# Exchanging the two key axes of the attention weights in the write of the second exponential

### Which function is being tuned?

```python
scores = jnp.einsum('bhlfc,bhmgc->bhlfmg', q, k) / jnp.sqrt(jnp.float32(c))
a = jax.nn.softmax(scores, axis=4)      # over m, 64 keys
a = jax.nn.softmax(a, axis=5)           # over g, 16 keys, of the probabilities above
z = jnp.einsum('bhlfmg,bhmgc->bhlfc', a, v)
```

### Which lines change?

The ring of eight slots becomes two rings of four. The tile is in the order (g, m) up to the second exponential, which reads it from `a_s` in order and writes it into the new ring `a_e` in the order (m, g): neighbouring elements of its input land 16 elements (64 bytes) apart. Column sums and column scaling then read the 16 weights of a column m as neighbours. The transposes read `a_e` in its own order, so that V has to come in the order (m, g) too, which is that of the activations as loaded; its projection reads `a_xs` instead of `a_x_keys`. The waits that free a slot are changed: a slot of `a_s` is free after the second exponential of the tile four before, a slot of `a_e` after its transposes.

```diff
@@ -213,7 +213,7 @@
 
 
 
-    QB = 8
+    SB, EB = 4, 4
     NEAR = F // 2
     DVE_SUMS = 10
     with ExitStack() as ctx:
@@ -223,7 +223,7 @@
         xs, ws = sb("a_xs", [P, 2, T]), sb("a_ws", [P, 2, SLOT])
         q_t, k_t, v = sb("a_q_t", [P, 2, T]), sb("a_k_t", [P, 2, T]), sb("a_v", [P, 2, TILES, C])
         x_keys = sb("a_x_keys", [P, T])
-        s = sb("a_s", [P, QB, T])
+        s, e = sb("a_s", [P, SB, T]), sb("a_e", [P, EB, T])
         minus_top = sb("a_minus_top", [P, 2, F])
         row_sum, row_inv = sb("a_row_sum", [P, 2, F]), sb("a_row_inv", [P, 2, F])
         col_sum, col_inv = sb("a_col_sum", [P, 2, L]), sb("a_col_inv", [P, 2, L])
@@ -288,7 +288,7 @@
             else:
                 for i in range(4):
                     at = (4 * (c - 4) + i) * P
-                    last = nc.tensor.matmul(ps_p[:, i * P:(i + 1) * P], x_keys[:, at:at + P], ws[:, par, 2 * P:3 * P], start=True, stop=True)
+                    last = nc.tensor.matmul(ps_p[:, i * P:(i + 1) * P], xs[:, par, at:at + P], ws[:, par, 2 * P:3 * P], start=True, stop=True)
             last.then_inc(projected, 1)
 
         @block.tensor
@@ -300,7 +300,7 @@
                     pe.wait_ge(turn_copied, 2 * t + half - 1)
                 for i in range(4):
                     at = (4 * half + i) * P
-                    last = transpose(nc, ps_t[:, half, i * P:(i + 1) * P], s[:, u % QB, at:at + P], k["ident"][:])
+                    last = transpose(nc, ps_t[:, half, i * P:(i + 1) * P], e[:, u % EB, at:at + P], k["ident"][:])
                 last.then_inc(turned, 1)
 
             def weigh(t, u, four):
@@ -370,22 +370,24 @@
                 act.wait_ge(maxed, 2 * t + 1)
                 if not isinstance(t, int) or t >= 2:
                     act.wait_ge(row_inverted, t - 1)
-                if not isinstance(t, int) or t >= QB:
-                    act.wait_ge(turned, 2 * (t - QB) + 2)
+                if not isinstance(t, int) or t >= SB:
+                    act.wait_ge(exp2, t - SB + 1)
                 for g in range(NEAR, F):
                     total = {} if g < DVE_SUMS else {"accum_out": row_sum[:, u % 2, g:g + 1]}
-                    last = nc.scalar.activation(s[:, u % QB, g * L:(g + 1) * L], ps_s[:, u % 2, g * L:(g + 1) * L], ACT.Exp,
+                    last = nc.scalar.activation(s[:, u % SB, g * L:(g + 1) * L], ps_s[:, u % 2, g * L:(g + 1) * L], ACT.Exp,
                                                 bias=minus_top[:, u % 2, g:g + 1], **total)
                 last.then_inc(exp_far, 1)
 
             def near(t, u):
                 act.wait_ge(shifted, t + 1)
-                nc.scalar.activation(s[:, u % QB, 0:NEAR * L], s[:, u % QB, 0:NEAR * L], ACT.Exp).then_inc(exp_near, 1)
+                nc.scalar.activation(s[:, u % SB, 0:NEAR * L], s[:, u % SB, 0:NEAR * L], ACT.Exp).then_inc(exp_near, 1)
 
             def second(t, u):
                 act.wait_ge(scaled1, t + 1)
-
-                nc.scalar.activation(s[:, u % QB], s[:, u % QB], ACT.Exp).then_inc(exp2, 1)
+                if not isinstance(t, int) or t >= EB:
+                    act.wait_ge(turned, 2 * (t - EB) + 2)
+
+                nc.scalar.activation(e[:, u % EB].rearrange("p (m g) -> p g m", g=F), s[:, u % SB].rearrange("p (g m) -> p g m", g=F), ACT.Exp).then_inc(exp2, 1)
 
             def head(n, par, first):
                 for j in range(8):
@@ -419,13 +421,13 @@
         def _(pool):
             def rows(t, u):
                 pool.wait_ge(row_inverted, t + 1)
-                view = s[:, u % QB].rearrange("p (g m) -> p g m", g=F)
+                view = s[:, u % SB].rearrange("p (g m) -> p g m", g=F)
                 pool.tensor_tensor(view, view, row_inv[:, u % 2, :, None].to_broadcast([P, F, L]), ALU.mult).then_inc(scaled1, 1)
 
             def columns(t, u):
                 pool.wait_ge(col_inverted, t + 1)
-                view = s[:, u % QB].rearrange("p (g m) -> p g m", g=F)
-                pool.tensor_tensor(view, view, col_inv[:, u % 2, None, :].to_broadcast([P, F, L]), ALU.mult).then_inc(scaled2, 1)
+                view = e[:, u % EB].rearrange("p (m g) -> p m g", g=F)
+                pool.tensor_tensor(view, view, col_inv[:, u % 2, :, None].to_broadcast([P, L, F]), ALU.mult).then_inc(scaled2, 1)
 
             def head(n, par, first):
                 for j in range(8):
@@ -461,15 +463,15 @@
 
             def shift(t, u):
                 dve.wait_ge(maxed, 2 * t + 2)
-                if not isinstance(t, int) or t >= QB:
-                    dve.wait_ge(turned, 2 * (t - QB) + 2)
-                nc.vector.tensor_tensor(s[:, u % QB].rearrange("p (g m) -> p g m", g=F)[:, 0:NEAR, :],
+                if not isinstance(t, int) or t >= SB:
+                    dve.wait_ge(exp2, t - SB + 1)
+                nc.vector.tensor_tensor(s[:, u % SB].rearrange("p (g m) -> p g m", g=F)[:, 0:NEAR, :],
                                         ps_s[:, u % 2].rearrange("p (g m) -> p g m", g=F)[:, 0:NEAR, :],
                                         minus_top[:, u % 2, 0:NEAR, None].to_broadcast([P, NEAR, L]), ALU.add).then_inc(shifted, 1)
 
             def column_sums(t, u):
                 dve.wait_ge(exp2, t + 1)
-                nc.vector.tensor_reduce(col_sum[:, u % 2], s[:, u % QB].rearrange("p (g m) -> p m g", g=F), AX.X, ALU.add).then_inc(col_summed, 1)
+                nc.vector.tensor_reduce(col_sum[:, u % 2], e[:, u % EB].rearrange("p (m g) -> p m g", g=F), AX.X, ALU.add).then_inc(col_summed, 1)
 
             def column_inverse(t, u):
                 dve.wait_ge(col_summed, t + 1)
@@ -479,7 +481,7 @@
 
             def row_sums(t, u):
                 dve.wait_ge(exp_near, t + 1)
-                nc.vector.tensor_reduce(row_sum[:, u % 2, 0:DVE_SUMS], s[:, u % QB].rearrange("p (g m) -> p g m", g=F)[:, 0:DVE_SUMS, :],
+                nc.vector.tensor_reduce(row_sum[:, u % 2, 0:DVE_SUMS], s[:, u % SB].rearrange("p (g m) -> p g m", g=F)[:, 0:DVE_SUMS, :],
                                         AX.X, ALU.add).then_inc(row_summed, 1)
 
             def row_inverse(t, u):
```

### What does the profiler show before the change?

One profiled execution on the slowest core, in us unless ns is written; L12 is line 12 of the kernel. 1 busy time (PEld: TensorE's weight loads), 2 busy tenths in 40 slices (PEclk: granted clock), 3 DMA queues, 4 the chain that ended last, 5 costly groups with the idle time before them and its releaser, 6 DMA issues. The chain is left out here.

```text
span 4397.5 us, 86315 instructions
## 1 busy us (share of the span) xinstructions
PE 4033.9 (92%) x24558; PEld 3034.5 (69%) x24558; DVE 3614.4 (82%) x6785; ACT 3081.6 (70%) x10918; POOL 3043.8 (69%) x2120
## 2 busy tenths in 40 slices
PE   6999999999999999999999999778699998999977
PEld 3776767777777777777777777645577776777645
DVE  3999999999999999999999999767466665666641
ACT  4999999999999999999999999723233332333231
POOL 1788888788878887888887888666466665666610
PEclk7999999999999999999999999988799998999968
DMA  3000000000000000000000000010000000000117
GB/s 117 20 20 14 20 14 20 14 20 14 20 20 14 20 14 20 14 20 15 19 20 14 20 14 20 15 32 29 28 9 9 9 8 20 9 9 9 35 65 257
DMA packets 94560, 118.52 MB, mean 27 GB/s; under 512 B 12034, under 2 KB 64336, under 8 KB 94352
## 3 DMA queue, kind: packets, MB, share of 16 engines
q1 hardware_dynamic: 91024, 112.13, 8.2%
q10 hardware_dynamic: 3328, 4.46, 0.3%
HBM read 90.84 MB, written 12.87 MB: 24 GB/s over the span
## 5 line engine op out<-in xcount | busy, mean ns | idle before, releaser
L428 POOL TENSOR_TENSOR a_s<-a_s,a_col_inv 128x1024 f32<-128x1024 f32 x512 | 1213.2, 2369 | 534.8 <-DVE a_col_inv L478 534.7
L311 PEld LDWEIGHTS a_ps_z<-a_v,a_a_t 128*128 128x128 f32 x8192 | 990.3, 193 | 415.9 <-issue 209.2
L377 ACT ACTIVATE a_s<-a_ps_s,a_minus_top 128x64 f32<-128x64 f32 x4096 | 1173.1, 420 | 134.2 <-DVE a_minus_top L459 112.8
L311 PE MATMUL a_ps_z<-a_v,a_a_t 128*128 128x128 f32 x8192 | 1014.7, 277 | 134.7 <-DVE acc L499 131.3
L423 POOL TENSOR_TENSOR a_s<-a_s,a_row_inv 128x1024 f32<-128x1024 f32 x512 | 1021.8, 1996 | 75.4 <-DVE a_row_inv L490 75.4
L472 DVE TENSOR_REDUCE a_col_sum<-a_s 128x64 f32<-128x1024 f32 x512 | 1000.0, 1953 | 2.5 <-ACT a_s L388 2.4
L325 PE MATMUL a_ps_s<-a_k_t,a_q_t 128*128 128x512 f32 x2048 | 969.8, 596 | 0.7 <-ACT a_v L359 0.7
L377 ACT ACTIVATION_READ_ACCUMULATOR a_s<-a_ps_s,a_minus_top 128x1 f32 x3072 | 823.8, 321 | 0.0
L459 DVE TENSOR_REDUCE a_minus_top<-a_ps_s 128x8 f32<-128x512 f32 x1024 | 687.0, 671 | 27.4 <-PE a_ps_s L325 27.4
L325 PEld LDWEIGHTS a_ps_s<-a_k_t,a_q_t 128*128 128x128 f32 x2048 | 373.2, 192 | 373.4 <-issue 365.8
L366 ACT ACTIVATE a_a_t<-a_ps_t 128x512 f32<-128x512 f32 x1024 | 611.8, 708 | 16.4 <-PE a_ps_t L37 15.8
(11 more groups left out here) (225 smaller groups left out, 5625.1 us busy)
## 6 DMA issues: line engine op xcount, KB each, us to landing
a_xs<-x_t SPq DMA_DIRECT2D x65, 512.0 KB, 3.7
ring_w<-in_L_ffn_weight SPq DMA_DIRECT2D x128, 256.0 KB, 6.8
a_ws<-w_att SPq DMA_DIRECT2D x65, 193.0 KB, 3.8
m_u_t<-u_t SPq DMA_DIRECT2D x128, 67.0 KB, 1.8
s_x_in<-in_x SPq DMA_DIRECT2D x16, 256.0 KB, 3.4
x_t<-s_x_t ACTq DMA_DIRECT2D x16, 256.0 KB, 2.9
f_x<-in_x SPq DMA_DIRECT2D x16, 256.0 KB, 2.6
u_t<-f_u_t SPq DMA_DIRECT2D x16, 256.0 KB, 2.7
```

The source lines that it names most:

```text
L311: last = nc.tensor.matmul(ps_z[:, u % 4, :], a_t[:, u % 2, i, :], v[:, u // 8, i, :], start=(i == 0), stop=(i == TILES - 1))
L377: last = nc.scalar.activation(s[:, u % QB, g * L:(g + 1) * L], ps_s[:, u % 2, g * L:(g + 1) * L], ACT.Exp, bias=minus_top[:, u % 2, g:g + ...
L428: pool.tensor_tensor(view, view, col_inv[:, u % 2, None, :].to_broadcast([P, F, L]), ALU.mult).then_inc(scaled2, 1)
```

### How long did it take before?

| what | before |
|---|---|
| median of three runs | 4394.26 us (4388.66 to 4401.52) |
| span of the profiled execution | 4397.5 us |
| PE busy | 4033.9 us (92%) |
| DVE busy | 3614.4 us (82%) |
| ACT busy | 3081.6 us (70%) |
| POOL busy | 3043.8 us (69%) |
| mean granted TensorE clock | 0.955 |

### What was expected?

The prediction took ScalarE to set the pace in the attention at 5.08 + 0.93 = 6.01 us a tile, 0.66 us more: 512 x 0.66 = 338 us, 4394 + 338 = 4732, say 4735 us, range 4660 to 4850.

### Faster or slower?

Slower: a run takes 5.8% more time than it did.

The kernel after takes 4651.86 us (median, 4648.29 to 4656.49) against 4393.22 us of the kernel before, timed beside it (the median of four runs): a ratio of 1.0583, 95% interval 1.0564 to 1.0602. The change makes the program 259 us slower.

A forecast was written before the change was run, and what follows sets the result against it.

The forecast's parts named there:

- The main cause: Attention, second exponential on ScalarE: writing 64 bytes apart adds 0.91 ns an element, from 1181 to about 2110 ns.
- VectorE's gain: Attention, column sum reading neighbours: from 1954 to about 1.2 us, VectorE falling from about 5.3 to 4.5 us a tile.
- The rings: Attention: rings of four slots are deep enough for lags of two and four tiles.
- ScalarE's sum of 6.01 us a tile: Attention: ScalarE's work of 5.08 us plus 0.93 us for the spread write, setting the pace, 0.66 us more a tile.
- The dearer case: Attention: ScalarE keeps its idle time, so 4394 + 512 x 0.93 = 4870 us; no chance of its own given.
- the likeliest case: Attention: ScalarE's work of 6.01 us sets the pace without its former idle time, 338 us more; slower had chance 0.87.
- strongest way to a faster kernel: Attention: spread SBUF write costs nothing extra, VectorE gains until TensorE and ScalarE bind, about 4270 us; faster had chance 0.10.

### Why the direction was right and the time too high

**The main cause, foreseen.** ScalarE sets the pace after the change, and what fills it is the spacing of the elements that the second exponential writes, 64 bytes apart. Its step from the end of the instruction before to its own end went from 945 to 1871 ns, 926 ns more for 1,024 elements; 1,024 x 0.91 = 930 ns had been forecast from the small copies elsewhere in the program that write 16 and 32 bytes apart. The forecast put these 930 ns on the mean of the instruction's record, 1181 to about 2110 ns; that mean measured 2503 ns. The records overlap more on an engine that hardly idles: with neighbours on both sides and ScalarE 99% busy the mean was 1384 ns and not 1181, while the step stayed at 945. The price is seen only in the steps. With this write alone put back to neighbours, and the wrong order left standing, the kernel took 4268.27 us, 0.9694 of the kernel before, against 1.0583 with the spread write. So the write costs 9% (1.0583 / 0.9694 = 1.092), and everything else in the change would have gained 3%.

The Trainium skill, in "SBUF — State Buffer", section "Door 1: The DMA port swizzle", says that SBUF has lines of 16 bytes and that each access that goes over to a new line pays. The traces agree in that four distances at which every fp32 element lies on a line of its own cost about the same for each: 0.91 ns at 16 bytes, 0.89 at 32, 0.90 at 64 in the write, 0.93 at 256 in the read. (The first two come from single copies out of PSUM, the one at 16 bytes against an exponential with neighbours.) The same note has 4 fp32, which are 16 bytes, as the distance that is free; here that distance cost 0.91 ns an element, and the measurement decides. No run has a distance under 16 bytes, so that the lines are the reason is not shown here.

**VectorE's gain, foreseen and of little use.** The column sum was forecast at about 1.2 us and took 1220 ns instead of 1954. But a gain on VectorE, full before the change, counts only up to the next full engine. Before, ScalarE had 51 us in 1,000 free, and the change put 0.83 us of work into every tile there. With the spread write kept and the column sum set back to its old spacing the kernel took 4693.94 us, 0.8% above the kernel after: that is what VectorE's 0.73 us a tile was worth behind a full ScalarE. It was lost once in eight tiles, where VectorE also reorders the next head's keys (1.6 us) and ScalarE then waits 0.53 us for VectorE's maxima.

**The rings, foreseen.** With two rings of four slots and nothing else changed the kernel took 4406.01 us against 4404.73, a ratio of 1.0.

**The step that was mis-sized: ScalarE's sum of 6.01 us a tile.** It measured 5.864; 512 x 0.146 = 75 us, nearly all of the 83 us between the forecast of 4735 and the 4652 that were measured, which lies 8 us under the range. (Most of the rest is the tile before the change, taken at 5.35 us where it measured 5.361, and the rounding up from 4732.) Two terms carry it.

- The write was added at its full 0.93 us, with nothing taken off at the exponential behind it (the near one, 512 elements of another tile, which the change does not touch). Together the two exponentials measured 0.83 us more. From end to end the near exponential fell from 520 to 428 ns, 47 us in 512 tiles. Where the exchange stood in the read instead of the write it stayed at 518 ns, and with neighbours on both sides too. From start to start it is the write that costs less, 810 ns instead of 926, and the near exponential takes 527 ns against 520. So what is shown is the price of the pair, 0.82 to 0.83 us, and not that the untouched instruction itself ran faster. The Trainium skill, in "ScalarE: Activation LUTs", section "What ACT_TABLE_LOAD costs", gives 186 ns + 0.833 ns an element for an activation with immediates, less 93 ns of overlap back to back. An estimate by that page for 1,024 and 512 elements is 946 and 520 ns, and the trace agrees with 945 and 519 to 520. The 428 ns behind the spread write are what that page's price for an element alone would make, an estimate of 0.833 x 512 = 427 ns. Whether a fixed part of about 92 ns is hidden behind the spread write, and why not behind a spread read, stays open.
- ScalarE's work was taken as its busy share, 0.9495 x 5.35 = 5.08 us. By the steps from end to end without waits it was 5.035 us (975 + 945 + 519 + 409 + 2187 ns for the copies of the transposes, the second, the near exponential, the copies of the projections and the far exponentials; medians for those that may wait, the mean for the copies of the projections). The steps hold 5.36 - 5.035 = 0.33 us of waiting a tile where the idle time in the profile held 0.28; the difference is 0.045 us a tile, 23 us in all.

The dearer case named beside the forecast (4870 us, if ScalarE kept its idle time) was not near: after the change its far exponentials, whose step is 302 ns shorter, waited 0.5 us in 1,000, so all of the idle time was taken up, as the likeliest case had it.

**The other side.** The forecast's strongest way to a faster kernel, that the spread write costs nothing, had 4270 us as its time, 0.972 of the kernel before. The run with the neighbouring write took 4268.27 us, 0.969, with TensorE and ScalarE both 99% busy and 5.11 us a tile, as that forecast had it. The size was right; its condition was not met.

### What carries over to other kernels?

Moving an access of wide spacing from one engine to another moves its price, here 0.8 to 0.9 ns for each fp32 element on ScalarE against 0.7 on VectorE (734 ns for 1,024). Ask whether the engine that takes it has that much idle time in the same stage: ScalarE at 95% busy had 0.3 us a tile for 0.83 us of work. A price for a spaced write can be looked for in small copies of the same trace that have such a write; two of them gave 0.91 and 0.89 ns here, and 0.90 was measured. On an engine that runs without a gap, count steps and not the mean of the records, and count them over the neighbour as well: the mean of an instruction that nobody touched rose here from 739 to 1171 ns, and its step fell by 92 ns from end to end while it rose by 7 from start to start.

### What did the runs show of the hardware?

- On ScalarE the spaced operand costs on either side of the instruction: an exponential of 1,024 fp32 elements took 945 ns from end to end with neighbours on both sides, 1871 with the write 64 bytes apart and 1896 with the read 256 bytes apart. Not expected was that the step of the following activation, of 512 elements, ends 92 ns sooner behind the spread write (428 instead of 520 ns) and not behind the spread read (518). With it, the pair takes 2299 ns with the spread write and 2414 with the spread read.
- GpSimd's scaling by columns took 1934 ns in the new order, where one factor holds for 16 neighbours, instead of 2370 in the old one, where the 64 factors are read along and again for each g. It is off the path; GpSimd waited 339 us in 1,000 ahead of it after the change.
